# Row sums and squares in place of the statistics instructions, bias rows laid out by the host, and two more weight products in halves

**Profiler page.** The page is one execution under the profiler, slowest core; times in us unless marked ns, Lnnn a source line. Parts: engine busy times, 40 slices in busy tenths (PEclk is TensorE's granted clock), DMA queues, the critical chain, the costliest instruction groups (busy, mean ns, idle before and its releaser), DMA issues.

```text
span 97.8 us, 2193 instructions; the slowest of 8 cores (94.9 to 97.8 us)
## 1 busy us (share of the span) xinstructions
PE 86.3 (88%) x754; PEld 75.5 (77%) x754; DVE 64.2 (66%) x204; ACT 61.5 (63%) x151; POOL 50.0 (51%) x134
## 2 busy tenths in 40 slices
PE   5948699995179999999999979999999999999980
PEld 5927488873178885888999849797998999899860
DVE  0617799701999999999999998897492440101060
ACT  6014449780469899516659899998588738247410
POOL 3410980195299733979663579956547991000000
DMA  2879989999100000000000000000000030010114
GB/s 63 175 200 297 266 135 50 70 138 336 50 0 7 0 0 7 3 0 3 0 7 0 0 0 0 0 3 7 0 0 0 0 107 0 7 54 19 35 54 161
DMA packets 6154, 5.51 MB, mean 56 GB/s; under 512 B 640, under 2 KB 5376, under 8 KB 6144
## 3 DMA queue, kind: packets, MB, share of 16 engines
q1 hardware_dynamic: 6144, 5.38, 25.2%
HBM read 4.33 MB, written 1.05 MB: 55 GB/s over the span
## 4 chain that ended last, share of the span: by engine, by line
PE 36%; DVE 24%; DMA 13%; SPq 10%; POOL 5%; issue 4%; ACT 3%; DVEq 0%; POOLq 0%
PE score_ps L717 18%; PE bank L717 17%; DMA Wa_sb<-w_att 13%; DVE scores_sb L636 7%; DVE stats L583 3%; SPq L292 3%; SPq L298 2%; DVE hT_r_lo L622 2%; POOL rstd L373 2%; DVE x_res L646 2%; DVE u L655 1%; SPq L289 1%; DVE x_out L700 1%; DVE a_products L569 1%; DVE x_res L661 1%
## 5 line engine op out<-in xcount | busy, mean ns | idle before, releaser
L354 POOL TENSOR_TENSOR rstd<-rstd,minus_half 128x1 f32<-128x1 f32 x24 | 13.8, 577 | 1.9
L490 ACT ACTIVATE scores_sb<-scores_sb 128x1024 f32<-128x1024 f32 x8 | 8.5, 1058 | 2.8 <-DVE scores_sb L636 2.5
L352 POOL TENSOR_TENSOR rstd<-meanvar,eps 128x1 f32<-128x1 f32 x24 | 4.6, 191 | 10.6 <-DVE meanvar L590 10.6
L583 DVE BATCH_NORM_STATS2 stats<-x_res 128x6 f32<-128x256 f32 x24 | 9.7, 416 | 0.1
L636 DVE TENSOR_TENSOR scores_sb<-score_ps,adjT 128x1024 f32<-128x1024 f32 x8 | 9.5, 1210 | 0.0
L717 PE MATMUL bank<-W_sb,hT 128*128 128x256 f32 x32 | 8.1, 382 | 0.0
L717 PE MATMUL score_ps<-W_sb,hT 128*128 128x256 f32 x32 | 7.9, 379 | 0.0
L717 PE MATMUL bank<-hT_r_hi,Wp_r_hi 128*128 128x256 f32 x12 | 3.6, 300 | 3.4 <-DVE hT_r_lo L614 3.3
L717 PEld LDWEIGHTS score_ps<-W_sb,hT 128*128 128x128 f32 x32 | 5.9, 190 | 0.8
L717 PEld LDWEIGHTS bank<-W_sb,hT 128*128 128x128 f32 x32 | 5.8, 190 | 0.7
L700 DVE TENSOR_TENSOR x_out<-score_ps,x_res 128x256 f32<-128x256 f32 x4 | 1.7, 422 | 7.0 <-PE score_ps L717 7.0
(11 more groups left out here) (160 smaller groups left out, 295.0 us busy)
## 6 DMA issues: line engine op xcount, KB each, us to landing
out_x<-x_out SPq DMA_DIRECT2D x8, 128.0 KB, 1.8
x_in<-x SPq DMA_DIRECT2D x3, 256.0 KB, 5.7
W_sb<-w_conv SPq DMA_DIRECT2D x3, 256.0 KB, 12.6
adjT<-adj_t SPq DMA_DIRECT2D x4, 128.0 KB, 6.1
adj_in<-adj SPq DMA_DIRECT2D x4, 128.0 KB, 5.6
x_in<-x SPq DMA_DIRECT2D x2, 128.0 KB, 2.2
Wp_sb<-w_heads SPq DMA_DIRECT2D x1, 256.0 KB, 5.2
Wg_sb<-w_gcn SPq DMA_DIRECT2D x1, 256.0 KB, 5.5
```

The lines of the kernel that those rows point to most:

```text
L352: nc.gpsimd.tensor_tensor(inv_std, meanvar[s][:, g, 1:2], eps[:, 0:1], ALU.add).then_inc(s_veps[l], 1)
L354: nc.gpsimd.tensor_tensor(inv_std, inv_std, minus_half[:, 0:1], ALU.pow).then_inc(s_rstd[l], 1)
L490: nc.scalar.activation(t, t, ACT.Tanh).then_inc(s_tanh[i], 1)
L583: nc.vector.bn_stats(stats[s][:, g, :], x_res[s][:, g, :]).then_inc(s_stats[l], 1)
```

**Timings so far.**

| | before |
|---|---|
| median of 3 runs | 100.57 us (100.49 to 101.97) |
| profiled execution | 99.61 us |
| its span, slowest core (core 5) | 97.8 us |
| busy: TensorE, VectorE | 86.3, 64.2 us |
| busy: ScalarE, GpSimd | 61.5, 50.0 us |
| TensorE's wait for VectorE's remainder of the head input (L614) | 3.3 us, once |
| centring of layer 2 on ScalarE (L456) | 8 of 510 ns |
| centring of layer 1 on VectorE (L608) | 8 of 343 ns |
| accumulator read on VectorE (L569), on ScalarE (L514) | 81 ns, 201 ns |
| copy of 128x256 out of PSUM on ScalarE (L447) | 8 of 383 ns |
| rounding of a 128x512 weight on ScalarE (L432) | 657 ns |

**Task.**

```python
h = jnp.maximum(_layernorm(x, axis=-1), 0.0)
x = x + _L0_gnn_ref(h, adj, Wp, bp, C)        # 8 heads: tanh(adj * Xc Xp^T) Xp, then relu
h = jnp.maximum(_layernorm(x, axis=-1), 0.0)
x = x + _L1_gnn_ref(h, adj, W, b)             # L @ (h W + b), L = D^-1/2 (adj + I) D^-1/2
h = jnp.maximum(_layernorm(x, axis=-1), 0.0)
x = x + _L2_gnn_ref(h, adj, W, a)             # attention softmax(masked leaky_relu) @ (h W), elu
h = jnp.maximum(_layernorm(x, axis=-1), 0.0)
x = x + _L3_gnn_ref(h, adj, W1, b1, W2, b2, W3, b3)   # three times adj @ (x W) + b, relu between

def _layernorm(x, axis=-1, eps=1e-05):
    m = jnp.mean(x, axis=axis, keepdims=True)
    v = jnp.var(x, axis=axis, keepdims=True)
    return (x - m) / jnp.sqrt(v + eps)
```

**Change tried.** For layers 1 and 2 the statistics instructions go. The addition of the residual also gives each row's sum; VectorE makes D times the row minus that sum; ScalarE squares and sums it; GpSimd makes the inverse standard deviation of the D-fold row from that. ReLU moves behind the transposition, and the ReLU of layer 0's output into its residual addition. Centring of layer 2 moves from ScalarE to VectorE, minus_mean of layer 2 is dropped. For layer 0, streams 1 to 3 take the inverse deviation of both graphs at once. The attention rows and two biases come from the host already repeated over the 128 partitions. Support 2 and 3 are in halves for streams 0, 1 and 2, with the weights of both split (ScalarE, GpSimd) and the activations split on VectorE. START has new numbers for nearly all steps.

```diff
-                sp.dma_start(a_sb[:], a_rows.partition_broadcast(P)).then_inc(s_a, 16)
+                sp.dma_start(a_sb[:], a_rows).then_inc(s_a, 16)
...
-                sp.dma_start(bg_sb[:, 0, :], b_gcn.partition_broadcast(P)).then_inc(s_b_gcn, 16)
+                sp.dma_start(bg_sb[:], b_gcn).then_inc(s_b_gcn, 16)
...
-                sp.dma_start(b3_sb[:, 0, :], b_out.partition_broadcast(P)).then_inc(s_b_out, 16)
+                sp.dma_start(b3_sb[:], b_out).then_inc(s_b_out, 16)
...
-                    pool.wait_ge(s_var[l], nth(f"variance{l}", q))
-                    nc.gpsimd.tensor_tensor(inv_std, meanvar[s][:, g, 1:2], eps[:, 0:1], ALU.add).then_inc(s_veps[l], 1)
+                    pool.wait_ge(s_square[l], nth(f"square{l}", q))
+                    nc.gpsimd.tensor_scalar(inv_std, squares[s][:, g:g + 1], float(D), EPS * D * D, ALU.mult,
+                                            ALU.add).then_inc(s_veps[l], 1)
...
-            def centre(l):
+            def square(l):
                 def step(q):
                     s, g = divmod(q, PAIR)
-                    act.wait_ge(s_negmean[l], nth(f"negmean{l}", q))
-                    nc.scalar.activation(xn[s][:, g, :], x_res[s][:, g, :], ACT.Relu,
-                                         bias=shift[s][:, g:g + 1]).then_inc(s_norm[l], 1)
+                    act.wait_ge(s_norm[l], nth(f"normalise{l}", q))
+                    nc.scalar.activation(squared[s][:, g, :], xn[s][:, g, :], ACT.Square, scale=1.0 / D,
+                                         accum_out=squares[s][:, g:g + 1]).then_inc(s_square[l], 1)
...
-                    nc.vector.tensor_scalar(xn[s][:, g, :], x_res[s][:, g, :], meanvar[s][:, g, 0:1], 0.0,
-                                            ALU.subtract, ALU.max).then_inc(s_norm[l], 1)
+                    nc.vector.tensor_scalar(xn[s][:, g, :], x_res[s][:, g, :], float(D), sums[s][:, g:g + 1],
+                                            ALU.mult, ALU.subtract).then_inc(s_norm[l], 1)
...
-                    nc.vector.tensor_tensor(lo, bank_chunks(q), hi.bitcast(f32), ALU.subtract).then_inc(s_hT_lo[l], 1)
+                    nc.vector.scalar_tensor_tensor(out=lo, in0=bank_chunks(q), scalar=0.0, in1=hi.bitcast(f32), op0=ALU.max,
+                                                   op1=ALU.subtract).then_inc(s_hT_lo[l], 1)
...
-                nc.vector.tensor_tensor(x_res[s][:, g, :], bank[s][:, part(g, D)], x_in[s][:, g, :],
-                                        ALU.add).then_inc(s_res0, 1)
+                nc.vector.scalar_tensor_tensor(out=x_res[s][:, g, :], in0=bank[s][:, part(g, D)], scalar=0.0,
+                                               in1=x_in[s][:, g, :], op0=ALU.max, op1=ALU.add,
+                                               accum_out=sums[s][:, g:g + 1]).then_inc(s_res0, 1)
...
+            def conv_hi(l):
+                def step(s):
+                    dve.wait_ge(s_conv[l], nth(f"conv{l + 1}_out", s))
+                    nc.vector.tensor_copy(hT_r[s][0][:], hT[s][:]).then_inc(s_cut_hi[l], 1)
+                return step
+
+            def conv_lo(l):
+                def step(s):
+                    hi, lo = hT_r[s]
+                    dve.wait_ge(s_cut_hi[l], nth(f"conv{l + 1}_hi", s))
+                    nc.vector.tensor_tensor(lo[:], hT[s][:], hi[:].bitcast(f32), ALU.subtract).then_inc(s_cut_lo[l], 1)
+                return step
...
-                    pe.wait_ge(s_w_convs[l + 1], 16)
-                    pe.wait_ge(s_conv[l], nth(f"conv{l + 1}_out", s))
-                    for k in range(KC):
-                        last = mm(bank_of(q)[:, 0:D], hT[s][:, k, part(g, N)], Wc_sb[l + 1][:, k, :], k == 0, k == KC - 1)
+                    if s in (SUPPORT2_HALVES, SUPPORT3_HALVES)[l]:
+                        pe.wait_ge(s_w_lo[f"conv{l + 2}"], 1)
+                        pe.wait_ge(s_cut_lo[l], nth(f"conv{l + 1}_lo", s))
+                        last = by_nodes(bank_of(q)[:, 0:D], q, Wc_r[l + 1], hT_r[s])
+                    else:
+                        pe.wait_ge(s_w_convs[l + 1], 16)
+                        pe.wait_ge(s_conv[l], nth(f"conv{l + 1}_out", s))
+                        for k in range(KC):
+                            last = mm(bank_of(q)[:, 0:D], hT[s][:, k, part(g, N)], Wc_sb[l + 1][:, k, :], k == 0,
+                                      k == KC - 1)
...
-        w_gcn=chunks(L1_gnn_W), w_att=chunks(L2_gnn_W), a_rows=np.ascontiguousarray(np.asarray(L2_gnn_a).reshape(2, -1)),
+        w_gcn=chunks(L1_gnn_W), w_att=chunks(L2_gnn_W), a_rows=rows(np.asarray(L2_gnn_a).reshape(2, -1)),
...
-        b_gcn=np.ascontiguousarray(L1_gnn_b), b_out=np.ascontiguousarray(L3_gnn_b3))
+        b_gcn=rows(L1_gnn_b), b_out=rows(L3_gnn_b3))
```

More of the change, by code:

```diff
@@ L21 @@
[L21 to L61, removed]
@@ L70 @@
[L70 to L77, removed]
@@ L95 @@
[L95 to L98, removed]
+    heads_hi=(7.41,),
+    heads_lo=(9.66,),
+    gcn_hi=(15.51,),
+    gcn_lo=(16.18,),
+    att_cols=(17.4,),
+    att_hi=(25.38,),
+    att_lo=(32.13,),
+    conv1_w_hi=(19.94,),
+    conv1_w_lo=(24.02,),
+    conv2_w_hi=(33.53,),
+    conv2_w_lo=(34.19,),
+    conv3_w_hi=(20.46,),
+    conv3_w_lo=(21.13,),
@@ new lines @@
+    bias_less_one=(44.61,),
+    stats0=(3.15, 4.4, 6.47, 6.8, 8.1, 8.8, 12.03, 11.1),
+    variance0=(3.6, 5.04, 7.13, 7.25, 9.13, 9.25, 12.49, 12.6),
+    scale0=(3.82, 5.25),
+    normalise0=(4.74, 6.17, 9.36, 8.5, 10.49, 10.79, 15.26, 14.96),
+    scale0p=(None, 7.47, 9.47, 13.6),
+    transpose0g=(5.2, 6.63),
+    relu0g=(5.71, 7.14),
+    project0g=(7.1, 8.24),
+    project_out=(9.42, 16.03, 16.74, 24.3),
+    transform=(10.35, 16.97, 17.84, 25.84),
+    transform_out=(11.42, 18.04, 19.46, 27.0),
@@ new lines @@
+    to_nodes=(13.12, 20.84, 21.38, 28.69),
+    nodes_out=(13.85, 22.4, 22.88, 29.81),
+    scores=(12.07, 18.7, 23.7, 27.65),
+    mask_scores0=(13.31, 21.91, 24.93, 30.54),
+    tanh0=(14.56, 23.36, 28.87, 31.79),
+    mask_scores1=(15.56, 19.93, 26.07, 28.88),
+    tanh1=(18.52, 21.46, 27.92, 30.29),
+    attend=(19.75, 24.74, 29.97, 32.9),
+    attend_out=(20.98, 25.97, 31.24, 34.13),
+    back=(21.82, 26.79, 32.12, 35.02),
+    residual0=(23.94, 23.23, 27.43, 27.82, 33.22, 32.83, 35.66, 36.67),
@@ new lines @@
+    degrees=(14.46, 21.58, 21.25, 23.62),
+    lap_a=(22.37, 26.98, 31.18, 25.26),
+    adj_mask=(14.78, 34.18, 21.07, 23.05),
+    lap_b=(28.51, 23.32, 30.48, 12.9),
+    lap_c=(29.32, 29.9, 35.43, 27.93),
+    transpose0=(None, 9.82, 11.26, 16.53),
+    relu0=(None, 10.55, 11.98, 17.46),
+    relu0_lo=(None, 11.43, 12.71, 18.8),
+    project=(None, 13.65, 15.09, 22.25),
+    normalise1=(24.57, 24.33, 28.21, 31.68, 33.94, 35.02, 36.43, 37.4),
+    square1=(25.02, 26.45, 36.12, 34.87, 36.87, 35.4, 39.28, 37.78),
@@ new lines @@
+    scale1=(26.21, 33.37, 37.56, 36.01, 39.11, 38.34, 46.39, 41.84),
+    transpose1=(27.23, 31.81, 31.07, 32.56, 36.18, 39.54, 40.63, 41.28),
+    relu1=(27.66, 32.73, 33.26, 33.0, 36.6, 42.03, 41.5, 41.77),
+    relu1_lo=(28.45, 33.61, 34.36, 34.69, 37.06, 42.45, 43.68, 43.35),
+    gcn=(29.23, 34.3, 37.56, 35.46, 38.82, 44.66, 47.92, 43.94),
+    gcn_out=(30.16, 36.05, 38.49, 37.64, 40.08, 46.06, 49.1, 44.96),
+    laplacian=(31.38, 37.13, 39.76, 38.28, 40.85, 48.85, 50.27, 46.21),
+    residual1=(32.02, 38.02, 40.59, 39.11, 41.99, 49.58, 51.27, 46.85),
@@ new lines @@
+    normalise2=(32.59, 38.87, 41.36, 39.84, 42.78, 50.35, 52.04, 47.42),
+    square2=(35.76, 39.64, 42.56, 40.88, 43.28, 50.75, 54.16, 47.8),
+    scale2=(36.79, 41.07, 43.06, 43.84, 45.26, 55.81, 54.68, 51.19),
+    transpose2=(33.99, 40.19, 43.61, 40.41, 43.39, 52.31, 52.77, 48.64),
+    relu2=(34.6, 40.62, 44.39, 41.24, 43.81, 53.3, 53.9, 49.06),
+    relu2_lo=(35.26, 41.03, 45.73, 41.66, 44.34, 53.74, 54.4, 50.02),
+    wh=(36.4, 41.93, 47.19, 42.66, 45.48, 55.74, 55.01, 50.7),
+    wh_out=(38.14, 42.92, 48.16, 44.69, 46.42, 56.67, 56.17, 52.05),
@@ new lines @@
+    spread=(38.72, 43.83, 49.29, 45.38, 47.08, 57.45, 56.91, 52.57),
+    z_out=(39.03, 44.14, 49.71, 45.69, 47.55, 59.19, 57.22, 53.05),
+    logits=(39.56, 44.67, 50.65, 46.45, 48.49, 59.85, 57.63, 53.45),
+    exp=(40.0, 45.08, 51.61, 46.85, 49.32, 60.25, 58.04, 54.52),
+    reciprocal=(40.52, 45.67, 52.28, 48.04, 50.59, 61.84, 58.57, 55.06),
+    normalise_probs=(40.71, 46.04, 52.47, 48.3, 50.83, 62.03, 58.76, 55.46),
+    product=(41.5, 46.65, 52.99, 49.84, 51.43, 62.78, 59.57, 57.02),
+    elu_exp=(42.3, 47.28, 53.63, 50.48, 52.78, 63.41, 60.64, 57.74),
@@ new lines @@
+    elu_relu=(43.02, 47.71, 54.73, 50.94, 54.07, 64.61, 61.06, 58.24),
+    residual2=(44.01, 48.16, 55.45, 51.71, 55.12, 65.06, 61.51, 58.73),
+    stats3=(45.34, 48.77, 55.91, 52.34, 57.91, 65.52, 61.97, 59.18),
+    variance3=(46.73, 49.49, 56.77, 53.34, 58.64, 65.97, 62.75, 60.13),
+    scale3=(47.17, 49.7, 56.98, 53.55, 59.12, 66.18, 62.97, 60.35),
+    normalise3=(48.52, 51.11, 58.42, 54.91, 60.91, 67.39, 64.17, 62.12),
```

(117 more changed lines are left out.)

51 lines of the change are left out of this document (3 added, 48 removed).

**Effect.** New time over old: 0.966, so faster.

| | before | after |
|---|---|---|
| median | 100.54 us (100.49 to 101.97, 4 runs) | 97.47 us (97.10 to 97.78, 4 runs) |
| profiled execution | 99.61 us | 97.57 us |
| its span, slowest core | 97.8 us (core 5) | 95.8 us (core 1) |

The ratio is 0.966, with a 95% interval of 0.957 to 0.975: faster by 3.1 us, where 5.8 us were forecast.

The account below looks back on a forecast made before the run. It took slow loads to bound the front, VectorE the stretch to about 57 us and TensorE that after 68 us. Loads 3.3, norms 2, halves 1.5, less 1 for ScalarE: 5.8 us gained, so 94.8 us, range 92.0 to 98.0.

Parts of the forecast that it names:

- Loads, forecast 3.3 us: At the front: fast reads remove VectorE's 5.0 us wait for the attention weights, and TensorE gets back about 3.3 us.
- Norms, forecast 2 less 1 for ScalarE: VectorE, busy until about 57 us: loses 9.1 us of statistics and aggregations, gains 4.0; 2 counted, 1 charged for ScalarE.
- 1 for ScalarE: Charge of 1 us for plus 6.5 us of ScalarE work in a stretch where it is often 90% busy.
- net 5 us less work: VectorE: 9.1 us of statistics and aggregations removed, 4.0 us of centrings and accumulator reads added; 2 us counted.
- Halves, forecast 1.5 us of gain: TensorE tail: products take 0.71 us in halves against 0.87 in full f32; 1.5 us should reach the end.
- 12 of them: Twelve TensorE tail products in halves save 1.9 us; 1.5 should arrive, as VectorE's extra cut lengthens each stream.
- The strongest way to the other side: Loads stay slow, squares make ScalarE limit the middle: about 100.5 us; chance of ending within 2% 0.10.

**Why the prediction was right, and its sum wrong.**

The forecast was 94.8 us with a range of 92.0 to 98.0; 97.47 us lies in it, near its upper end. Direction and range were right, but the sum of 5.8 us was 2.7 too large, and it came as near only because two errors partly cancelled: the norms brought more than was counted, the loads and above all the halves less.

The main cause of the gain is twofold. The attention weights no longer wait behind slow broadcasts, without which nothing is gained (the changed kernel with the broadcasts put back took 100.11 us). And the lighter norms, with the new order of steps, shorten the stretch from the last residual of layer 0 to that of layer 1 from 17.9 to 15.3 us. What ate the rest is a third thing that wasn't in the sum: VectorE standing still behind GpSimd. A mask that begins while GpSimd subtracts a weight's rounded part (1.3 us) ends only 0.15 us behind it, after up to 1.38 us in place of 0.28. With three of the four adjacency masks moved away from GpSimd's long instructions, and nothing else changed, the kernel took 94.92 us.

**Loads, forecast 3.3 us: right mechanism, too large.** With the host's rows as the only change to the kernel before, the front was 2.0 us shorter (last residual of layer 0 at 39.5 in place of 41.5 us, median of the cores whose clock didn't fall) and the kernel took 98.24 us. The 3.3 us was TensorE's wait on the slowest core of one execution, where VectorE waited 5.0 us for the attention weights; the eight cores waited 0.6 to 5.0. The latest full-clock core gained 2.7 us there. A cause that makes one core the slowest is worth at most the distance to the next limit.

**Norms, forecast 2 less 1 for ScalarE: too small.** The kernel before with the host's rows and the changed kernel with f32 supports differ mainly by the norms and the order of steps: from the last residual of layer 0 to the end 53.0 against 50.7 us, so 2.3 us, where 1 was counted. Norms and order were not tried apart. Before, VectorE was busy for 17.4 of the 17.8 us between the last residuals of layers 0 and 1, and some 7 us of the chain of waits ran through it. That its net 5 us less work paid by only half has a visible reason: in the changed kernel (core 5) the chain there runs through GpSimd, which makes four inverse deviations one after the other, from 47.1 to 50.9 us. ScalarE's 16 squares (415 ns, and 197 ns for each read of the sum) are in that chain with 0.4 us; their price as a whole was not measured.

**Halves, forecast 1.5 us of gain: wrong in sign as the kernel stood.** The step that failed is "12 of them save 1.9 us, of which 1.5 should reach the end". The saving is real (last stage 19.5 to 17.6 us), but with f32 supports alone the changed kernel's last residual came 1.5 us earlier (89.9 in place of 91.4 us, medians of the full-clock cores), and it took 96.01 us (97.47 and 97.01 for the changed kernel). The sum left out two things. With halves the last normalisation comes 0.8 us later after the last residual of layer 1; the sum took only 0.4 us for this, and did not price the cuts of the activations into halves, 6.7 us on VectorE, more than the 5 us that the norms save it. And the weights' remainders on GpSimd, 1.3 us each, lie beside VectorE's masks, which the new order had moved there: 1056 ns in place of 283. With halves, moving the masks brings the last residual of layer 0 2.3 us forward; with f32 supports only 0.1. So the halves themselves don't cost the time, their place beside the masks does: with the masks out of the way they gain about 0.4 us.

**The sum, by stages** (medians of the full-clock cores). Front: 2.0 us won by the loads, 0.3 more by norms and order (39.5 to 39.2 us with f32 supports), 2.6 lost with the halves (39.2 to 41.8): 0.3 us later than before. Behind it: norms and order 2.3, halves 1.1 (1.9 less 0.8), together 3.4 us. Net 3.1 us, which is also the difference of the measured times. That the two agree to a tenth is partly luck, for the time goes by the slowest core, in the changed kernel one whose clock fell: in the two profiles the slowest cores' spans differ by 2.0 us only (97.8 and 95.8).

**The strongest way to the other side** (loads slow whatever their layout, squares making ScalarE the limit) did not happen: 290 GB/s in place of 66, and the stretch with the squares got shorter. The prediction looked for trouble on ScalarE and gave GpSimd no thought, though two 1.3 us instructions were added to it.

**What to carry to other kernels.**

Work moved onto GpSimd must be placed against the instructions of VectorE that it holds up (here the masks, the centrings and a_products, which read and write SBUF alone, and not the ones with an input in PSUM), or it is paid on VectorE; it shows as a mean that rises for an instruction nobody rewrote, not as a wait. Read the gain of a removed load wait from all cores, not from the slowest one. And when a part shortens the last stage, check what it puts in front of that stage: here 1.9 us won there cost 3.4 us earlier, 2.3 of them only because of where the masks stood.

**What the runs showed of the hardware that was not expected.**

- Repeating one row in the load was slow: attention rows and bias passed at about 66 GB/s on the slowest core, while the loads of the changed kernel passed at 290 in the same stretch. The read of a_rows landed 7.1 to 11.0 us after its issue before, 5.0 to 6.3 us after. Whether the source address repeated within a core or shared by eight is at fault was not tried.
- VectorE's 0.28 us mask became 1.19 to 1.38 us beside a GpSimd subtraction of 1.27 to 1.36 us, ending 0.15 us behind it each time. It goes the other way too: on core 3 of the changed kernel's repeat a mask and a remainder began together (22.32 and 22.31 us), and there the mask took its 0.28 us and the remainder 1.43. On two cores (one in each profile of the changed kernel) the masks averaged 387 and 558 ns by chance of timing, and these came earliest to the last residual of layer 0, at 40.9 and 41.0 us against a median of 41.8.
- An early fall of the clock makes a core the slowest: on two cores of the changed kernel's profile TensorE's clock was at 0.5 for some 3 us in and around the first projection, and they came to the last residual of layer 0 at 43.3 and 43.9 us against 41.8. The near-idle stretch before it doesn't tell which core falls: in the repeat of the changed kernel a core that began the projection at 8.59 us after a wait of 1.48 us kept the full clock, and one that began at 7.70 us without a wait fell. Before the change one core had this too (first projection 3.64 us), but it waited only 1.6 us for the attention weights and its span of 96.5 us was below the median of the eight: there the slowest core was the one that waited 5.0 us.
